# Graph network kernel: the copy of the edge attributes issued first, as four large transfers, instead of in shares within the first attention stage

### What is the reference?

```python
# x: 12500 x 256, src and dst: 200000 edges (dst sorted), edge_attr_64: 200000 x 64, all float32 or int32
def gat_conv(h, src, dst, W, al, ar, residual):
    feat = (h @ W).reshape(N, H, D)                       # H = 4 heads, D = 64
    el, er = jnp.sum(feat * al, -1), jnp.sum(feat * ar, -1)
    e = jax.nn.leaky_relu(el[src] + er[dst], 0.2)
    ex = jnp.exp(e - jax.ops.segment_max(e, dst)[dst])
    a = ex / jax.ops.segment_sum(ex, dst)[dst]
    rst = jax.ops.segment_sum(feat[src] * a[:, :, None], dst)
    ...                                                   # + h if residual
    return jax.nn.elu(rst).reshape(N, H * D)

h = jnp.maximum(_layernorm(x), 0.0)
x = x + gat_conv(gat_conv(h, ..., residual=False), ..., residual=True)
h = jnp.maximum(_layernorm(x), 0.0)
gate = sigmoid(silu(edge_attr_64 @ W1 + b1) @ W2 + b2)    # the only use of edge_attr_64
aggr = segment_sum(gate * h[src], dst)
x = x + h + silu(concatenate([h, aggr]) @ U1 + c1) @ U2 + c2
```

### What does the change do?

The copy is taken out of the attention stage and issued in the first block, on ScalarE's queue, as four transfers of 50,000 edges each. Each has 400 rows of 125 x 64 floats (32,000 bytes). The transfer of the zeros behind the attributes stays in the next block, on the same queue. Nobody waits for the copy in the blocks that follow, up to the sort of the attributes.

```diff
-        self.share = e // self.NI // 16 * 16
-        self.attr_copies = self.NI + 1 + (self.NI * self.share < e)
+        self.parts = 4
+        self.attr_copies = self.parts + 1
...
-def constants(nc, K):
+def constants(nc, S, K, M, attr):
...
+        @block.scalar
+        def _(act):
+            share = S.E // S.parts
+            for n in range(S.parts):
+                rows = slice(n * share, n * share + share)
+                act.dma_start(M.attr[rows, :].rearrange("(a b) f -> a (b f)", b=125),
+                              attr[rows, :].rearrange("(a b) f -> a (b f)", b=125)).then_inc(M.attr_up, 16)
...
                     tables(i + 2, p)
-                    if attr is not None:
-                        share = bass.ds(i * S.share, S.share)
-                        sp.dma_start(M.attr[share, :].rearrange("(a b) f -> a (b f)", a=16),
-                                     attr[share, :].rearrange("(a b) f -> a (b f)", a=16)).then_inc(M.attr_up, 16)
-            if attr is not None and NI * S.share < S.E:
-                sp.dma_start(M.attr[NI * S.share:S.E, :], attr[NI * S.share:S.E, :]).then_inc(M.attr_up, 16)
...
-        constants(nc, K)
+        constants(nc, S, K, M, attr)
...
-        attend(nc, S, K, M, er3, acc, 1, attr)
+        attend(nc, S, K, M, er3, acc, 1)
```

More of the change, by code:

```diff
@@ L68, in __init__ @@
         self.LAST = n - (self.NT - 1) * P
+        assert e % (4 * 125 * 16) == 0
         assert self.LAST < P and self.NT % (2 * G4) == 2
@@ L844, in _, with attend @@
             link.run(dve.tensor_tensor(er3[:, :, 2, :], rest[:, :, :], er3[:, :, 1, :], ALU.subtract))
-def attend(nc, S, K, M, er3, acc, layer, attr=None):
+def attend(nc, S, K, M, er3, acc, layer):
     NI = S.NI
```

### What did one profiled run look like?

The page is one execution under the profiler, slowest core; times in us unless marked ns, Lnnn a source line. Parts: engine busy times, 40 slices in busy tenths (PEclk is TensorE's granted clock), DMA queues, the critical chain, the costliest instruction groups (busy, mean ns, idle before and its releaser), DMA issues. The chain is left out here.

```text
span 9460.8 us, 167081 instructions
## 1 busy us (share of the span) xinstructions
PE 7465.0 (79%) x30590; PEld 5066.4 (54%) x30591; DVE 6165.5 (65%) x17895; ACT 4709.1 (50%) x16247; POOL 5203.2 (55%) x5301
## 2 busy tenths in 40 slices
PE   0557777777765577777777319999999999999989
PEld 0434444444434344444444207777777777777778
DVE  3357777777765677777777776666666666666643
ACT  0347777777762577777777543222322232223222
POOL 1067777777761777777777434444444444444420
PEclk8766666776678677666666559999999999999999
DMA  3235555555552444444444543222332223323233
GB/s 57 98 113 149 147 149 148 150 149 148 149 142 110 118 128 128 130 129 128 128 131 128 157 149 85 80 80 78 82 81 80 79 79 80 82 80 80 79 93 107
DMA packets 752416, 1061.74 MB, mean 112 GB/s; under 512 B 451805, under 2 KB 540939, under 8 KB 750683
## 3 DMA queue, kind: packets, MB, share of 16 engines
q0 software_dynamic: 266736, 753.44, 28.2%
q1 hardware_dynamic: 485562, 307.90, 11.8%
q10 hardware_dynamic: 80, 0.02, 0.0%
HBM read 976.45 MB, written 137.16 MB: 118 GB/s over the span
## 5 line engine op out<-in xcount | busy, mean ns | idle before, releaser
L957 POOL DMA_INDIRECT attend_G<-table,attend_index x3392 | 3392.0, 1000 | 1171.4 <-issue 869.4
L1004 PE MATMUL attend_psP<-attend_G,attend_hot 128*128 128x260 f32 x6656 | 2835.6, 559 | 549.3 <-DVE all_acc L1132 173.3
L1039 ACT ACTIVATE attend_G<-attend_G 128x64 f32<-128x64 f32 x13312 | 3199.9, 334 | 6.8
L1400 POOL DMA_INDIRECT messages_G<-h,messages_index x1696 | 1656.6, 977 | 1828.5 <-PE messages_psP L1450 788.8
L1004 PEld LDWEIGHTS attend_psP<-attend_G,attend_hot 128*128 128x128 f32 x6656 | 1544.7, 263 | 1155.7 <-ACT attend_G L1039 706.1
L1442 PE MATMUL messages_psG<-messages_W,messages_hidden 128*128 128x256 f32 x6672 | 1888.9, 406 | 0.0
L1483 ACT ACTIVATE messages_gate<-messages_psG 128x512 f32<-128x512 f32 x834 | 497.9, 597 | 2063.0 <-PE messages_psG L1442 2063.0
L1136 DVE TENSOR_TENSOR all_acc<-all_acc,attend_psP 128x260 f32 x3120 | 1312.8, 421 | 192.5 <-DVE all_acc L1136 53.0
L1442 PEld LDWEIGHTS messages_psG<-messages_W,messages_hidden 128*128 128x128 f32 x6672 | 1133.7, 190 | 285.2 <-issue 0.7
L1534 DVE SCALAR_TENSOR_TENSOR messages_G<-messages_gate,messages_G 128x512 f32<-128x512 f32 x834 | 579.2, 695 | 857.4 <-ACT messages_gate L1483 842.5
L1552 DVE TENSOR_TENSOR all_acc<-all_acc,messages_psP 128x256 f32 x1664 | 696.5, 419 | 298.2 <-DVE messages_G L1534 177.1
(11 more groups left out here) (221 smaller groups left out, 7169.7 us busy)
## 6 DMA issues: line engine op xcount, KB each, us to landing
attend_local_b<-local_row SPq DMA_DIRECT2D x212, 512.0 KB
attend_G<-table,attend_index POOLq DMA_INDIRECT x3392
messages_rbf<-attr SPq DMA_DIRECT2D x1696, 32.0 KB
attr<-in_edge_attr_dram SPq DMA_DIRECT2D x104, 480.0 KB, 4.6
messages_G<-h,messages_index POOLq DMA_INDIRECT x1696
table<-project_row POOLq DMA_DIRECT2D x48, 520.0 KB, 3.4
h<-project_h POOLq DMA_DIRECT2D x24, 512.0 KB, 3.2
renew_hin<-h SPq DMA_DIRECT2D x24, 512.0 KB, 3.8
```

The costliest lines, as they stand in the source:

```text
L957: pool.indirect_dma_start(G[:, p, u, :], None, M.table, bass.IndirectOffsetOnAxis(index[:, p, u:u + 1], 0))\
L1004: pe.matmul(psP[:, u % BANKS, 0:ROW], hot[:, p, u, :], G[:, p, u, :], start=True, stop=True).then_inc(summed, 1)
L1039: ins = act.activation(row, row, ACT.Copy, scale=G[:, p, u, h * HW + D:h * HW + HW])
L1400: pool.indirect_dma_start(G[:, p, u, :], None, M.h3, bass.IndirectOffsetOnAxis(index[:, p, u:u + 1], 0))\
```

### How long did it take before?

| what | value |
|---|---|
| median of 3 runs | 9481.33 us (9479.79 to 9487.67) |
| span of the profiled execution | 9460.8 us |
| busy: PE, DVE, POOL, ACT | 79%, 65%, 55%, 50% |
| setup blocks: first weights loaded from | 230.6 us |
| first attention stage: shares of the copy issued | 579.2 to 2799.0 us |
| a share of the copy | 480.0 KB, x104 |
| DMA traffic | 1061.74 MB, mean 112 GB/s |

### Faster or slower?

The kernel now needs 0.92% more time.

The changed kernel takes 9571.47 us (median of 4 runs, 9565.48 to 9577.37) against 9480.66 us before in the same comparison. The ratio is 1.0092, 95% interval 1.0078 to 1.0107: the change makes the kernel 0.92% slower, about 91 us. The profiled execution of the changed kernel has a span of 9563.8 us.

The account below looks back on a forecast made before the run. The prediction took the first attention stage and the setup's small transfers, sharing DMA engines with the copy, to decide: 9481 - 60 + 115 = 9536 us, lowered to 9530, with 9445 to 9595 us in 8 of 10 cases.

Parts of the forecast that it names:

- The gain in the attention stage: First attention stage: without the copy's shares its 1,664 gathers take about 2,175 us, not 2,239, giving back about 60 us.
- The length of the copy: DMA engines, from the first microseconds: 51.2 MB take about 165 us, perhaps 130 if the large rows flow better.
- The small elements outlast the copy: Setup: engines take turns between queues, so the 3,126 four-byte elements hold VectorE until 140 to 185 us, not 43.8.
- the rest of the setup finds free engines again: Setup after VectorE has the ends of the blocks: later transfers find the DMA engines free; no separate size given.
- The loss in the setup: Setup: all later steps hang on VectorE's late start on the ends of the blocks, a loss put at 115 us.
- its bracket: Setup: VectorE starts on the ends of the blocks at 140 to 185 us instead of 43.8.
- part of the elements might slip through: Setup: some small elements may pass beside the copy, so the sum of 9536 us was lowered to 9530.
- The other side: Setup: elements served at little cost, copy hidden behind VectorE's 80 us counting, loss 15 us, total 9436 us; chance of faster 0.24.

### Why was the prediction right in its direction and gave only about half of the size?

The kernel became 91 us slower where about 50 were forecast, because the copy, issued first, fills all DMA engines for about 165 us and the setup's small transfers have to share the engines with it in turns. VectorE gets the list of the 1,563 blocks' ends at 181.6 us instead of 43.8, and everything behind it in the setup hangs on that list. With the copy issued only after that list has landed, the kernel takes as long as before the change (ratio 1.0000, 0.9991 to 1.0010).

**The gain in the attention stage, forecast at 60 us.** The prediction compared the pace of the first attention stage, which carried the shares of the copy, with that of the second. The sense is right: without any copy the kernel is 46 us faster than before (30 to 61 by the interval), and in the changed kernel's trace the first layer gives back about 50 us. The forecast lies at the upper end of this. It rested on one stretch of each stage, where one gather more or less in 600 us moves it by 5 us: the second stage's 459 gathers there were 454 to 457 in the same stretch of all later traces. The clock is not the reason for the gain: with the copy issued behind the list of ends, the first stage issued 460 gathers in the 600 us at a granted clock of 0.69, and 446 at the same 0.69 before the change. SyncE's issuing can hardly be it either, since it issued each share behind the turn's tables and then had nothing to do (in one turn a share at 1208.63 us for 0.56 us, and the next table at 1226.71). That leaves the transfers themselves: TensorE waited 58.7 us for the gathers in this stretch before the change, and 45.0 to 52.6 us in the five traces without shares. No run tried the issuing and the transfers apart.

**The length of the copy, forecast at 165 us from the extra share of the first stage's queue.** The last of the four lands at about 167 us. This step held.

**The small elements outlast the copy, and the rest of the setup finds free engines again.** Held. The prediction put VectorE's start at 140 to 185 us, and it was 181.6. In the 60 us from 100 to 160 us, 77 elements went through beside 408 packets of the copy, one for one if three engines carry the elements (3/16 of 408 is 76.5). The padding was hit too, by 65.5 us. Copying the edge lists ahead of it took 21.5 us longer, and its second load took 49.9 us to land instead of 5.9, because its 8 pieces on each engine, behind 8 of the first load, waited a turn of the copy each. With the copy in pieces of 6,400 bytes instead of 50,000 that load landed after 13.6 us. The Trainium skill ("DMA: Bandwidth & Descriptors", "Queues, rings and completion order") says that an engine goes round the queues that have work and changes over only at the end of a packet, typically 9 to 17 descriptors (one descriptor moves one piece). The trace agrees on the turns. Their size was one piece here, of 50,000 or of 4 bytes alike: the 77 elements started one by one, never more than 1.98 us apart, and every third one about one piece of the copy (2.43 us) later. So for these transfers the measurement decides against the 9 to 17.

**The loss in the setup, put at 115 us.** This is the term that was mis-sized: it was 138 us at the start on the ends and 141 us at the end of the setup. The sum took a middle of its bracket, as if the copy could run at 130 us, and took off 6 us more since part of the elements might slip through. Neither happened. By the prediction's own row the copy took 165 us, some 14 us of elements followed behind it, and from 100 to 160 us only one element in forty got through. With 141 in place of 115 and 50 in place of 60 the sum is 9481 - 50 + 141 = 9572 us, and the measurement is 9571.47 us. That the two meet to the microsecond is luck, as the 50 comes from one pair of traces: the first layer's part took 2602.8 us with the shares, and 2537.5 to 2553.2 us in the five traces without them.

**The other side, small elements served at little cost, 9436 us.** It did not come true in this order of issue. Half of its mechanism is real: VectorE's 80 us of counting do hide a part of the copy. With the copy issued when the list of ends had landed, the setup lost 42 us instead of 141. It was the elements ahead of the counting that could not slip by.

**The two waits, that of the padding and that for the ends, are not two costs.** With the copy issued about 27 us later, so that the padding was free of it, the kernel was no faster but 1.13% slower than before (1.0096 to 1.0130), since the copy then ended later, at about 187 us, and VectorE got the ends behind it, at 198.3 us.

### What carries over to other kernels?

A bulk transfer that nobody waits for is not free at the head of a kernel: there small transfers gate everything, and each of their pieces on an engine can cost one piece of the bulk. Count pieces on an engine, not bytes: a list with more pieces than the bulk has left lands only behind the end of the bulk (here 11 to 14 us behind). Issue the bulk behind the last small transfer that gates a stretch of pure computation, and compare what it then costs with what its shares cost where they are now; here that was 42 us against about 46, and there was nothing to win (ratio 1.0000).

### What did the runs show of the hardware that was not expected?

- The 400 rows of 32,000 bytes did not go as such: each transfer of 12.8 MB went as 256 pieces of 50,000 bytes, 16 on each engine, so neighbouring rows were joined and cut anew.
- Issuing stands still when much is queued. The second load of the ends took SyncE 4.87 us to issue before the change, 76.98 us beside the copy, and 160.71 us when the copy began together with it. With 6,400-byte pieces ScalarE needed 99.4 us for its four transfers and 29.4 us for 16 KB of zeros behind them, where four transfers of large pieces took 2.88 us. Since all engines pass from block to block together, this alone held the padding back until 100 us.
- A copy from device memory to device memory ran at about 330 GB/s over all engines (46.30 MB in 140 us), and with pieces of 6,400 bytes as fast (8.27 MB in 25 us).
